# GNN megakernel: the edge MLP's first product in fp32 from the raw features, one output half in each row half of TensorE

**Profile.** One profiled execution on the slowest core, in us unless ns is written; L12 is line 12 of the kernel. 1 busy time (PEld: TensorE's weight loads), 2 busy tenths in 40 slices (PEclk: granted clock), 3 DMA queues, 4 the chain that ended last, 5 costly groups with the idle time before them and its releaser, 6 DMA issues.

```text
span 5209.1 us, 117164 instructions
## 1 busy us (share of the span) xinstructions
PE 4451.0 (85%) x30257; PEld 2963.8 (57%) x30257; DVE 2859.2 (55%) x7958; ACT 2260.2 (43%) x4902; POOL 3210.4 (62%) x3346
## 2 busy tenths in 40 slices
PE   2898899997999999979999999999996888888883
PEld 1444444443444444457777777777775666666662
DVE  5333333332222222246666666666666888888886
ACT  2455455443444444446666666666661111111110
POOL 0777777776777777755444444444445767777671
PEclk7888888887888888889999999999997888888886
DMA  5454554444555555543333333333333555555552
GB/s 188 138 143 142 143 143 142 143 142 133 164 163 164 163 164 164 163 136 114 113 113 112 114 114 114 115 111 114 112 111 114 156 149 151 148 152 146 154 148 80
DMA packets 470943, 715.29 MB, mean 137 GB/s; under 512 B 154099, under 2 KB 363636, under 8 KB 470772
## 3 DMA queue, kind: packets, MB, share of 16 engines
q0 software_dynamic: 159936, 436.95, 29.6%
q1 hardware_dynamic: 185300, 142.92, 9.6%
q10 hardware_dynamic: 125664, 134.92, 8.1%
HBM read 598.82 MB, written 115.61 MB: 137 GB/s over the span
## 4 chain that ended last, share of the span: by engine, by line
PE 44%; issue 16%; POOL 10%; DVE 10%; DMA 10%; ACT 4%; DVEq 3%; SPq 1%; ACTq 1%; POOLq 0%
POOL rows L509 10%; DMA rows<-table,idx 5%; PE ps_fold L600 5%; PE ps_sum L579 5%; PE ps_edge L624 4%; PE ps_edge L778 3%; PE ps_edge L652 3%; PE ps_edge L651 3%; PE ps_edge L650 3%; PE ps_edge L647 2%; PE ps_node L525 2%; PE ps_sum L588 2%; DMA arena<-in_rbf 2%; PE ps_node L526 2%; PE ps_sum L583 2%
## 5 line engine op out<-in xcount | busy, mean ns | idle before, releaser
L509 POOL DMA_INDIRECT rows<-table,idx x3332 | 3208.1, 963 | 1813.9 <-issue 1016.2
L1374 ACT COPY parts<-ps_sum 96x256 f32<-96x256 f32 (+1 forms) x1176 | 427.8, 364 | 1797.0 <-PE ps_sum L588 983.0
L600 PEld LDWEIGHTS ps_fold<-stacked,parts 96*128 96x128 f32 (+1 forms) x4704 | 674.6, 206 | 461.8 <-issue 378.5
L600 PE MATMUL ps_fold<-stacked,parts 96*128 96x32 f32 (+1 forms) x4704 | 755.5, 285 | 140.7 <-DVE acc L986 117.1
L986 DVE TENSOR_TENSOR acc<-acc,ps_fold 128x64 f32 x1176 | 260.1, 221 | 829.4 <-PE ps_fold L600 752.9
L579 PE MATMUL ps_sum<-rows,hot 128*32 128x256 f32 x4998 | 613.2, 428 | 44.7 <-DMA rows<-table,idx 44.2
L624 PE MATMUL ps_edge<-arena,m_sums 128*128 128x384 f32 (+1 forms) x882 | 493.1, 676 | 129.4 <-DMA arena<-in_rbf 129.1
L778 PE MATMUL ps_edge<-zeros,ident 128*128 128x512 bf16 x1764 | 570.4, 439 | 0.0
L1015 DVE SCALAR_TENSOR_TENSOR rows<-ps_edge,ew,rows 128x256 f32<-128x256 f32 x833 | 384.9, 481 | 227.1 <-PE ps_edge L652 218.4
L652 PE MATMUL ps_edge<-wc_hi,split 128*128 128x256 f32 x1666 | 468.3, 281 | 0.0
L651 PE MATMUL ps_edge<-wc_lo,split 128*128 128x256 f32 x1666 | 468.2, 281 | 0.0
(11 more groups left out here) (192 smaller groups left out, 7299.5 us busy)
## 6 DMA issues: line engine op xcount, KB each, us to landing
r<-arena ACTq DMA_DIRECT2D x294, 192.0 KB
r_sb<-r SPq DMA_DIRECT2D x294, 192.0 KB
rows<-table,idx POOLq DMA_INDIRECT x3332
arena<-in_raw SPq DMA_DIRECT2D x496, 96.0 KB
h_t_in<-h_t ACTq DMA_DIRECT2D x196, 128.0 KB
h_t<-h_new_t ACTq DMA_DIRECT2D x147, 128.0 KB
table<-t_out ACTq DMA_DIRECT2D x98, 128.0 KB
arena<-in_rbf SPq DMA_DIRECT2D x147, 48.0 KB
```

Of the source, the lines that this page charges most:

```text
L509: pool.indirect_dma_start(rows[:, t, :], None, table[l], bass.IndirectOffsetOnAxis(ap=idx[:, t:t + 1], axis=0)).then_inc(rows_in[k], 16)
L600: mm = pe.matmul(ps_acc[:, c, :], parts[0:n * WIN, k % 2, c * P:(c + 1) * P], stacked[0:n * WIN, :], start=True, stop=True, skip_group_che ...
L1374: act.copy(parts[0:n * WIN, k % 2, :], ps_parts[0:n * WIN, :]).then_inc(parts_out, 1)
```

**Old kernel.**

| what | value |
| --- | --- |
| time, median of 3 runs (lowest to highest) | 5211.41 us (5209.72 to 5213.06) |
| the profiled execution: its time, its span | 5210.93 us, 5209.1 us |
| mean granted TensorE clock, whole span | 0.877 |
| layer 2, 3200 to 3400 us: PE busy, DVE busy, ACT busy, POOL busy | 180.72, 136.37, 133.06, 98.69 of 200 us |
| granted clock in that stretch | 1.00 |
| same stretch of layer 2, DMA share of the 16 engines | 0.39 |

**Task.**

```python
polarity = jnp.clip(edge_attr[:, 0:1], 0.0, 1.0)
raw = edge_attr[:, 1:]                                # 64 features per edge
e = jax.nn.relu(raw @ W_e1.T + b_e1) @ W_e2.T + b_e2
gated = e * (polarity + 0.01)
edge_emb = gated @ W_le.T + b_le
msg = jax.nn.relu(x[src] + edge_emb)
aggr = jax.ops.segment_sum(msg, dst, num_segments=x.shape[0])
```

**Patch.** A becomes one fp32 product of 64 rows for each half of the 256 outputs: the first half from partitions 0 to 63 of the raw features, the second from partitions 64 to 127, each with the fp32 weight of the same partitions, each into a PSUM bank of its own. ScalarE's rounded copy (`act_x_hi`), VectorE's low part (`ve_x_lo`), their buffer and semaphores go. The full relu output gets a second buffer, so ScalarE may be one group further ahead of VectorE's subtraction. The load of the raw features waits for A instead of for the low part.

```diff
--- before.py
+++ after.py
@@ -101,8 +101,7 @@
         flag_i = sb("flag_i", [P, 1], I32)
         eps = sb("eps", [P, 1])
         zeros = sb("zeros", [P, 2, P])
-        we1_hi = sb("we1_hi", [P, D])
-        we1_lo = sb("we1_lo", [P, D])
+        we1 = sb("we1", [P, D])
         be1 = sb("be1", [P, 2])
         wc_hi = sb("wc_hi", [P, 2, D])
         wc_lo = sb("wc_lo", [P, 2, D])
@@ -125,8 +124,7 @@
 
 
         raw = arena[:, 0:3 * MW].rearrange("p (b n) -> p b n", b=3)
-        x_t = split[:, 3 * MW:5 * MW].rearrange("p (b n) -> p b n", b=2)
-        r_full = arena[:, 5 * MW:7 * MW].rearrange("p (c n) -> p c n", c=2)
+        r_full = arena[:, 3 * MW:7 * MW].rearrange("p (b c n) -> p b c n", b=2, c=2)
         r_hi = split[:, 7 * MW:11 * MW].rearrange("p (b c n) -> p b c n", b=2, c=2)
         r_lo = split[:, 11 * MW:15 * MW].rearrange("p (b c n) -> p b c n", b=2, c=2)
         u_ring = arena[:, 0:RING * 3 * 8 * C].rearrange("p (t j c) -> p t j c", t=RING * 3, j=8)
@@ -217,8 +215,6 @@
         r3_in = [sem(f"r3_in{m}") for m in range(MB)]
 
         raw_in = [sem(f"raw_in{k}") for k in range(NG)]
-        x_hi_done = sem("x_hi_done")
-        x_done = sem("x_done")
         r_lo_done = sem("r_lo_done")
         r3_lo_done = sem("r3_lo_done")
         parts_out = sem("parts_out")
@@ -343,7 +339,7 @@
                 place = {"e2": w_e2, "le": w_le}[name] if name in ("e2", "le") else W(name)
                 sp.dma_start(place, io["weights"][n, :, :].rearrange("(c p) d -> p c d", p=P)).then_inc(s_weights, 16)
             sp.dma_start(b12.rearrange("p r d -> p (r d)"), io["b12"].partition_broadcast(P)).then_inc(s_weights, 16)
-            for dst, name in ((we1, "we1"), (m1[:, :], "m1"), (m2[:, :], "m2"), (m3[:, :], "m3"), (m4, "m4"),
+            for dst, name in ((we1[:, :], "we1"), (m1[:, :], "m1"), (m2[:, :], "m2"), (m3[:, :], "m3"), (m4, "m4"),
                               (be2, "be2"), (be1[:, :], "be1")):
                 sp.dma_start(dst, io[name]).then_inc(s_weights, 16)
 
@@ -413,7 +409,7 @@
             for k in groups:
                 t0, n = GROUPS[k]
 
-                sp.wait_ge(x_done, i * NG + k - 2 + NG)
+                sp.wait_ge(a_done, (i * NG + k) * 2 - 4 + 2 * NG)
                 pass_waits(sp)
                 for half in range(2):
                     sp.dma_start(raw[half * C:(half + 1) * C, k % 3, 0:n * P],
@@ -626,20 +622,19 @@
         def pe_a(pe, i, k):
 
             t0, n = GROUPS[k]
-            pe.wait_ge(x_done, i * NG + k + 1 + NG)
+            pe.wait_ge(raw_in[k], i * 32 + 32)
             for c in range(2):
 
                 pe.wait_ge(r_done, (i * NG + k) * 2 + c + 1)
-                out = ps_edge[:, c, 0:n * P]
-                pe.matmul(out, rounded(we1_hi[:, c * P:(c + 1) * P]), rounded(x_t[:, k % 2, 0:n * P]), start=True, stop=False)
-                pe.matmul(out, rounded(we1_lo[:, c * P:(c + 1) * P]), rounded(x_t[:, k % 2, 0:n * P]),
-                          start=False, stop=True).then_inc(a_done, 1)
+                half = slice(c * C, (c + 1) * C)
+                pe.matmul(ps_edge[:, c, 0:n * P], we1[half, c * P:(c + 1) * P], raw[half, k % 3, 0:n * P],
+                          start=True, stop=True).then_inc(a_done, 1)
 
         def pe_z(pe, i, k):
 
 
             t0, n = GROUPS[k]
-            pe.wait_ge(r_lo_done, i * NG + k + 1 + 1)
+            pe.wait_ge(r_lo_done, i * NG + k + 1 + 2)
             for t in range(t0, t0 + n):
 
                 pe.wait_ge(z_read, i * TPI + last_use(t, 2, TPI) + 1 + TPI)
@@ -882,9 +877,6 @@
             step("m4_hi", ve.tensor_copy(rounded(m4_hi[:, :]), m4[:, :]))
             ve.wait_ge(s_pre, PRE["m4_hi"])
             step("m4_lo", ve.tensor_tensor(rounded(m4_lo[:, :]), m4[:, :], m4_hi[:, :], ALU.subtract))
-            step("we1_hi", ve.tensor_copy(rounded(we1_hi[:, :]), we1))
-            ve.wait_ge(s_pre, PRE["we1_hi"])
-            step("we1_lo", ve.tensor_tensor(rounded(we1_lo[:, :]), we1, we1_hi[:, :], ALU.subtract))
             ve.wait_ge(s_prep_mm, 2)
             step("wc_hi", ve.tensor_copy(rounded(wc_hi[:, :, :]), ps_edge[:, 0:2, 0:D]))
             ve.wait_ge(s_pre, PRE["wc_hi"])
@@ -986,18 +978,11 @@
             ve.tensor_tensor(acc[:, :, bass.ds(start, WIN)], acc[:, :, bass.ds(start, WIN)], ps_acc,
                              ALU.add).then_inc(added, 1)
 
-        def ve_x_lo(ve, i, k):
-
-            n = GROUPS[k][1]
-            ve.wait_ge(x_hi_done, i * NG + k + 1)
-            lower = x_t[C:P, k % 2, 0:n * P]
-            ve.tensor_tensor(rounded(lower), raw[C:P, k % 3, 0:n * P], lower, ALU.subtract).then_inc(x_done, 1)
-
         def ve_r_lo(ve, i, k):
 
             n = GROUPS[k][1]
             ve.wait_ge(r_done, (i * NG + k) * 2 + 2 + 2)
-            ve.tensor_tensor(rounded(r_lo[:, k % 2, :, 0:n * P]), r_full[:, :, 0:n * P], r_hi[:, k % 2, :, 0:n * P],
+            ve.tensor_tensor(rounded(r_lo[:, k % 2, :, 0:n * P]), r_full[:, k % 2, :, 0:n * P], r_hi[:, k % 2, :, 0:n * P],
                              ALU.subtract).then_inc(r_lo_done, 1)
 
         def ve_r3_lo(ve, l, i, m):
@@ -1220,7 +1205,6 @@
                     for m in MLP_REST_AT[l][k]:
                         ve_r3_lo(ve, l, i, m)
                     if l == 2:
-                        ve_x_lo(ve, i, k)
                         ve_r_lo(ve, i, k)
                         ve_msg(ve, i, it, k)
                     if l == 3:
@@ -1234,10 +1218,7 @@
                         ve_add(ve, l, it, k, w, nw, w * WIN)
                 return
             if l == 2 and first:
-                ve_x_lo(ve, i, 0)
-                ve_x_lo(ve, i, 1)
                 ve_r_lo(ve, i, 0)
-                ve_x_lo(ve, i, 2)
             if l < 3:
                 ve_hot(ve, l, it, 0, 0, 1)
                 ve_hot(ve, l, it, 1, 0, 1)
@@ -1256,8 +1237,6 @@
                         ve_hot(ve, l, it, 0, 0, 1)
                     ve_u(ve, i, it, k, 1)
                 node(2 * k)
-                if l == 2:
-                    ve_x_lo(ve, *ahead(i, k + 3))
                 if l == 3 and k + 1 < NG:
                     ve_hot(ve, l, it, k + 1, 0, 1)
                 if k == 0 and l == 3:
@@ -1356,14 +1335,6 @@
                 act.dma_start(r3_dram[bass.ds(i, 1), q, :, :, m * MW:(m + 1) * MW].rearrange("a h j n -> (a j) h n"),
                               r_out[q * C:(q + 1) * C, m, :, :]).then_inc(r3_out[m], 16)
 
-        def act_x_hi(act, i, k):
-
-            n = GROUPS[k][1]
-            act.wait_ge(raw_in[k], i * 32 + 32)
-
-            act.wait_ge(a_done, (i * NG + k) * 2 - 2 + 2 * NG)
-            act.copy(rounded(x_t[:, k % 2, 0:n * P]), raw[:, k % 3, 0:n * P]).then_inc(x_hi_done, 1)
-
         def act_parts(act, it, k, w, nw):
 
 
@@ -1386,7 +1357,7 @@
 
                     act.wait_ge(r_lo_done, i * NG + k + 1)
                 act.activation(rounded(r_hi[:, k % 2, c, 0:n * P]), ps_edge[:, c, 0:n * P], ACT.Relu, bias=be1[:, c:c + 1])
-                act.activation(r_full[:, c, 0:n * P], ps_edge[:, c, 0:n * P], ACT.Relu, bias=be1[:, c:c + 1]).then_inc(r_done, 1)
+                act.activation(r_full[:, k % 2, c, 0:n * P], ps_edge[:, c, 0:n * P], ACT.Relu, bias=be1[:, c:c + 1]).then_inc(r_done, 1)
 
         def act_relu_msg(act, i, k):
             t0, n = GROUPS[k]
@@ -1500,17 +1471,13 @@
                     for m in MLP_OUT_AT[l][k]:
                         act_r3_out(act, l, i, m)
                     if l == 2:
-                        act_x_hi(act, i, k)
                         act_relu_a(act, i, k)
                         act_relu_msg(act, i, k)
                     with act.Fori(0, nw) as w:
                         act_parts(act, it, k, w, nw)
                 return
             if l == 2 and first:
-                act_x_hi(act, i, 0)
-                act_x_hi(act, i, 1)
                 act_relu_a(act, i, 0)
-                act_x_hi(act, i, 2)
             for k in range(NG):
                 for stage, m in MLP_AT[l][k]:
                     act_mlp(act, l, i, stage, m)
@@ -1522,7 +1489,6 @@
                     node(2 * k)
                     act_relu_msg(act, i, k)
                     act_parts_behind(act, it, k, first)
-                    act_x_hi(act, *ahead(i, k + 3))
                     node(2 * k + 1)
                 elif l == 3:
                     node(2 * k)
@@ -1575,7 +1541,6 @@
         w_le = carve(2, D)
         b12 = carve(2, D)
         be2 = carve(2)
-        we1 = carve(D)
         m4 = carve(D)
         bc_rest = carve(2, D)
         bc_parts = rows[:, 14:17, :]
@@ -1598,8 +1563,7 @@
         ve_base_regs = []
 
         PRE = {n: i + 1 for i, n in enumerate(
-            ["zeros", "base0", "acc0", "dst_f", "base_f", "m4", "bias0", "m4_hi", "m4_lo", "we1_hi",
-             "we1_lo", "wc_hi", "wc_lo", "bc_zero", "bc_hi", "bc_r1",
+            ["zeros", "base0", "acc0", "dst_f", "base_f", "m4", "bias0", "m4_hi", "m4_lo", "wc_hi", "wc_lo", "bc_zero", "bc_hi", "bc_r1",
```

(2 more changed lines are left out.)

**Estimate beforehand.** The prediction took TensorE to set layer 2's pace: 5211 us less 75 us of saved waits plus 15 us for the first product is 5151 us, with 9 us for returning waits 5160 us; range 5110 to 5260 us.

**Outcome.** Run time went down by 2.6%.

The changed kernel takes 5078.7 us (median of 4 runs, 5075.2 to 5080.6), the kernel before 5211.7 us in the same comparison: ratio 0.9744, 95% interval 0.9727 to 0.9761, 133 us less.

The account below looks back on a forecast made before the run.

Parts of the forecast that it names:

- What bounds the layer: Layer 2: TensorE sets the pace, busy nine tenths at full clock; its idle time is mostly z waiting for VectorE, some 155 us.
- What the removed work is worth: VectorE's queue in layer 2: without low part and wait for ScalarE's copy, about half of TensorE's 155 us waits go, 75 us.
- The first product: A on TensorE: 0.8 us a group if row halves run side by side, against 0.75 us; 15 us more in all.
- The way to be slower: A's halves one after the other on TensorE: 1.3 instead of 0.75 us a group, +160 us, about 5285 us; slower 0.23.
- Waits that return: Allowance of 9 us for waits that return on the relus and the sums, taking 5151 us to 5160 us.
- The second relu buffer: Second buffer for the full relu output: the prediction's sum has no term for it.

**Why the direction was right and the size wrong.**

The measured outcome is 133 us less (5211.7 to 5078.7 us). The main cause: VectorE's low part of the raw features, and above all its wait for ScalarE's rounded copy, stood ahead of the messages in VectorE's queue and made TensorE stand idle 155 us over the layer for PSUM buffers; without them it stands idle there for 20 us. With both operations put back at their places and coupled as before, though nothing reads their result, the kernel took 5217.5 us: all of the gain was gone, and it was 8 us slower than before.

- *What bounds the layer.* The prediction took TensorE as what sets the pace, at full clock, with waits for VectorE as its idle time. Right: TensorE was busy 903 of 1000 us before and 984 after at a granted clock of 1.00, and 136 us less idle time came with a layer 133 us shorter. The two are near each other by the balance of two larger terms: counted from start to start of its matmuls, TensorE lost 157 us less by this wait, and the new product costs about 24 us more.
- *What the removed work is worth: the step that failed.* The prediction put half of the 155 us of waits on the removed operations, 75 us, and left the other half to the node's work, which also stands in VectorE's queue. In fact 136 us went. The node's work alone delays VectorE little: after the change it stands where it stood, and all that TensorE still waits is 47 times 0.4 us. What turned it into stalls was the sum in one queue: in one stall of the kernel before that was followed back, VectorE stood idle 1.46 us for ScalarE, worked 0.56 us on the low part, then spent 1.09 us on an addition and the node's work, all ahead of the message that frees a buffer of the second product. The prediction had both numbers of the side chain, 134 us idle in 1000 us and 0.53 us of work a group, and then took half of the waits by a guess, without a row for the share, where it could have followed a stall back.
- *How the cost splits.* VectorE's operation alone, not waiting for ScalarE: +58 us (5136.4 us). ScalarE's copy alone: +10 us (5089.2 us). Both, not coupled: +78 us (5156.8 us). Both, with VectorE waiting for ScalarE: +139 us (5217.5 us). So the wait between the two engines costs 61 us by itself, as much as VectorE's operation and far more than ScalarE's.
- *The first product.* The prediction said 0.8 us for a group if the row halves run side by side, 0.05 us more than before, 15 us in all. That they run side by side was right; the size was too low. It measured 0.85 us against 0.81 us in a group of three tiles and 0.77 us in both kernels in a group of two, so the mean before was 0.81 us and not 0.75 us. The term left out the first matmul behind the product, which comes up to 0.10 us later to its successor than before. Together that is about 0.12 us for each of 245 groups of three tiles, 29 us; by the length of the layer less its waits it is 24 us. It rested on three products in column parts of the array that took 0.56 us together, little more than one; row halves do the same.
- *The way to be slower.* The prediction said that the halves one after the other would give about 5285 us. With both halves in the same rows the kernel took 5231.6 us: the cost on TensorE was a little more than feared (1.49 us against 1.3 us for a group of three tiles, and 0.85 us with the halves side by side), but it buried all waits for VectorE (no wait of TensorE for another engine is listed in the layer), and the 153 us it added to the changed kernel gave a time 0.4% above that of before. The 5285 us were too high because they kept about half of the waits beside a longer TensorE.
- *Waits that return.* The prediction added 9 us for waits moving to the relus and the sums. None of this showed: the 24 to 29 us of the new product account for all that the layer gained beside the wait for buffers. VectorE now waits 263.5 us in 1000 us for TensorE, and that costs nothing, as TensorE sets the pace.
- *The second relu buffer.* The prediction gave it nothing, and with one buffer again the kernel took 5079.2 us, no different from 5078.7 us.

The row halves bear out a rule of the Trainium skill, "TensorE: Matmul & The Clock Gate", in its table "Why this matters for your kernels": matmuls with a contraction below 128, whose operands are cut at different starts of 32 partitions, fall into different row groups and run at the same time. By that rule the two halves cost about what one costs. The trace agrees, for halves of 64 rows: they took 0.64 us less side by side than in the same rows.

The Trainium skill, "FP8 and Floating Point Precision", section "TensorE Precision Notes", says that true fp32 goes through the array four times. An estimate by that, at one column a cycle and the granted clock of 1.00 (2.4 GHz), is 4 x 384 / 2400 = 0.64 us for one product of 384 columns and 4 x 256 / 2400 = 0.43 us for one of 256. The trace agrees: the second half added 0.64 us in the same rows, and a product of 256 columns took 0.44 us.

**What to carry to other kernels.**

A short operation whose result isn't urgent can still be costly if it waits for another engine at a place in a queue ahead of work that is urgent: here such a wait cost 61 us, as much as the 58 us of the operation itself. To price its removal, follow two or three of the bottleneck's stalls back through the queues, and ask for each whether it would be there without the operation; the guessed half was off by a factor of two. Count a wait from start to start of the matmuls around it, as the listed idle time is less: 136 against 157 us here. Where a contraction has only 64 rows and the operand lies in memory twice anyway, a full fp32 product in two row halves can cost nearly what an fp32r product of split operands costs (0.85 against 0.81 us for three tiles, and some 0.1 us behind it), without the splitting.

**What was not expected of the hardware.**

Two fp32 products in separate row halves overlap completely although a semaphore wait stands between them and each increments a semaphore at its end: 0.85 us together, and 0.64 us more when both use the same rows.

The first matmul of the second product takes 0.22 us to its successor in some places and 0.12 us in others. It is not the fp32 product ahead of it alone that decides this, as the slow form also stands behind an fp32r matmul, at the third tile of a group, here of the changed kernel beside the second tile of the same group:

```profile
3211.30 0.19 PEld L642 LDWEIGHTS ps_edge<-bc,ones 128*128 128x128 f32 x1
3211.41 0.28 PE L642 MATMUL ps_edge<-bc,ones 128*128 128x256 f32 x1
...
3211.53 0.28 PE L645 MATMUL ps_edge<-wc_hi,split 128*128 128x256 f32 x1
...
3212.24 0.19 PEld L642 LDWEIGHTS ps_edge<-bc,ones 128*128 128x128 f32 x1
3212.24 0.38 PE L642 MATMUL ps_edge<-bc,ones 128*128 128x256 f32 x1
...
3212.46 0.28 PE L645 MATMUL ps_edge<-wc_hi,split 128*128 128x256 f32 x1
```

The step is 0.12 us where the weight load starts 0.12 us ahead of its matmul, and 0.22 us where both start together. In layer 2 that is so at 350 of 833 tiles before and at 540 of 833 after, among them all first tiles of a group in the changed kernel, which stand behind the fp32 product. Why the weight load comes late there was not tested.
